# Output products from split operands, with the low part of the normalised queries on GpSimd

## The edit

The output product becomes three float32r passes. For it ScalarE rounds each normalised query chunk (`qn_hi`) and GpSimd subtracts (`qn_lo`), with two buffers for each and for `qn`; the mixing matrices get a high part on ScalarE and a low part on VectorE, in two halves of partitions. On ScalarE, the rounding of the tokens (`x_hi`) and the fill of the rows for the scatter stand behind the chunk loop instead of in it.

```diff
@@ -123,10 +123,11 @@
         k_hi, k_lo = sb("k_hi", [P, TILES, HD], F32R), sb("k_lo", [P, TILES, HD], F32R)
         q_act = sb("q_act", [P, CH, S])
         g_hi, g_lo = sb("g_hi", [P, HD], F32R), sb("g_lo", [P, HD], F32R)
-        mixed = sb("mixed", [P, CH, D])
+        mixed_hi, mixed_lo = sb("mixed_hi", [P, CH, D], F32R), sb("mixed_lo", [P, CH, D], F32R)
         kT = sb("kT", [P, KT_SLOTS, S])
         ksum = sb("ksum", [P, CH])
-        qn = sb("qn", [P, 4, S])
+        qn = sb("qn", [P, 3, S])
+        qn_hi, qn_lo = sb("qn_hi", [P, 2, S], F32R), sb("qn_lo", [P, 2, S], F32R)
         rows = sb("rows", [P, TILES, TOPK, ROW])
         zeros = sb("zeros", [P, BLK // P, ROW])
         warm = sb("warm", [P, 2])
@@ -380,6 +381,10 @@
             pool.wait_ge(xT_h, 1)
             low(xT_lo[:, :], xT_raw[:, 0:S], xT_hi[:, :]).then_inc(xT_l, 1)
             for b in range(B + 2):
+                if 1 <= b <= B:
+                    for c in range(CH):
+                        pool.wait_ge(qn_h, CH * (b - 1) + c + 1)
+                        low(qn_lo[:, c % 2, :], qn[:, c % 2, :], qn_hi[:, c % 2, :]).then_inc(qn_l, 1)
                 if b < B:
                     pool.wait_ge(x_h, b + 1)
                     low(x_lo[:, :, :], x_raw[:, b * TILES:(b + 1) * TILES, :], x_hi[:, :, :]).then_inc(x_l, 1)
@@ -441,8 +446,7 @@
                     if c == 0:
                         pe.wait_ge(xT_l, b + 1)
                         if prev:
-                            pe.wait_ge(m_top, 2 * b - 1)
-                            pe.wait_ge(m_low, 2 * b - 1)
+                            pe.wait_ge(m_low, 4 * b - 2)
                     if c >= 2:
                         pe.wait_ge(kT_done, CH * b + c - 1)
                     at = slice(c * P, (c + 1) * P)
@@ -451,8 +455,7 @@
                 def turn_keys(c):
                     pe.wait_ge(kT_done, CH * b + c + 1)
                     if c == 0 and prev:
-                        pe.wait_ge(m_top, 2 * b)
-                        pe.wait_ge(m_low, 2 * b)
+                        pe.wait_ge(m_low, 4 * b)
                     if c >= 2:
                         pe.wait_ge(k_l, CH * b + c - 1)
                     for t in range(TILES):
@@ -473,11 +476,11 @@
                 def output(c):
                     if c == 0:
-                        pe.wait_ge(m_top, 2 * b)
-                        pe.wait_ge(m_low, 2 * b)
+                        pe.wait_ge(m_low, 4 * b)
                         pe.wait_ge(x1_done, TILES * p)
-                    pe.wait_ge(qn_done, CH * p + c + 1)
-                    mm(psO[:, :], mixed[:, c, :], qn[:, c % 4, :], start=c == 0, stop=c == CH - 1).then_inc(o_pe, 1)
+                    pe.wait_ge(qn_l, CH * p + c + 1)
+                    three(psO[:, :], mixed_hi[:, c, :], mixed_lo[:, c, :], qn_hi[:, c % 2, :], qn_lo[:, c % 2, :],
+                          start=c == 0, stop=c == CH - 1).then_inc(o_pe, 1)
                 def queries(c):
                     if c < 2:
@@ -676,6 +679,12 @@
                         act.wait_ge(g_pe, 2 * b)
                     hi(k_hi[:, :, c * P:(c + 1) * P], bankA[2 + c % 2].rearrange("p (t d) -> p t d", d=P)).then_inc(k_h, 1)
+                def query_hi(c):
+                    act.wait_ge(qn_done, CH * p + c + 1)
+                    if c >= 2:
+                        act.wait_ge(o_pe, CH * p + c - 1)
+                    hi(qn_hi[:, c % 2, :], qn[:, c % 2, :]).then_inc(qn_h, 1)
+
                 def query(c):
                     act.wait_ge(q_pe, CH * b + c + 1)
                     if prev:
@@ -700,19 +709,22 @@
                 if cur:
                     key(0)
-                    if b == 0:
-                        act.wait_ge(in_xr0, 16)
-                    act.wait_ge(g_pe, 2 * b)
-                    hi(x_hi[:, :, :], x_raw[:, b * TILES:(b + 1) * TILES, :]).then_inc(x_h, 1)
                 for c in range(CH):
                     if cur and c + 1 < CH:
                         key(c + 1)
                     if cur:
                         key_hi(c)
+                    if prev:
+                        query_hi(c)
                     if old and c == 3:
                         exponents()
-                    if old and c == 5:
-                        fill()
+                if cur:
+                    if b == 0:
+                        act.wait_ge(in_xr0, 16)
+                    act.wait_ge(g_pe, 2 * b)
+                    hi(x_hi[:, :, :], x_raw[:, b * TILES:(b + 1) * TILES, :]).then_inc(x_h, 1)
+                if old:
+                    fill()
                 if cur:
                     for c in range(CH):
                         query(c)
@@ -737,7 +749,9 @@
                         act.wait_ge(m_pe, 2 * b + h + 1)
                         if h == 0:
                             act.wait_ge(o_pe, CH * b)
-                        hi(mixed[0:DH, h * CH // 2:(h + 1) * CH // 2, :], psA_m[0:DH, h, :, 0, :]).then_inc(m_top, 1)
+                        for a in range(2):
+                            at = slice(a * DH, (a + 1) * DH)
+                            hi(mixed_hi[at, h * CH // 2:(h + 1) * CH // 2, :], psA_m[at, h, :, a, :]).then_inc(m_top, 1)
             for b in range(B + 2):
                 attention(b)
@@ -825,9 +839,9 @@
                 def normalise(c):
                     dve.wait_ge(bc_pe, CH * p + c + 1)
-                    if c >= 4:
-                        dve.wait_ge(o_pe, CH * p + c - 3)
-                    dve.tensor_tensor(qn[:, c % 4, :], q_act[:, c, :], psG[:, c % 2, :], ALU.mult).then_inc(qn_done, 1)
+                    if c >= 2:
+                        dve.wait_ge(qn_l, CH * p + c - 1)
+                    dve.tensor_tensor(qn[:, c % 2, :], q_act[:, c, :], psG[:, c % 2, :], ALU.mult).then_inc(qn_done, 1)
                 def key_lo(c):
                     dve.wait_ge(k_h, CH * b + c + 1)
@@ -910,10 +924,11 @@
                     lo(g_lo[:, cols], psG[:, h, :], g_hi[:, cols]).then_inc(g_l, 1)
                 def mixed_low(h):
-                    dve.wait_ge(m_pe, 2 * b + h + 1)
-                    if h == 0:
-                        dve.wait_ge(o_pe, CH * b)
-                    dve.tensor_copy(mixed[DH:P, h * CH // 2:(h + 1) * CH // 2, :], psA_m[DH:P, h, :, 1, :]).then_inc(m_low, 1)
+                    for a in range(2):
+                        at = slice(a * DH, (a + 1) * DH)
+                        dve.wait_ge(m_top, 4 * b + 2 * h + a + 1)
+                        lo(mixed_lo[at, h * CH // 2:(h + 1) * CH // 2, :], psA_m[at, h, :, a, :],
+                           mixed_hi[at, h * CH // 2:(h + 1) * CH // 2, :]).then_inc(m_low, 1)
                 for c in range(CH):
                     if prev:
```

More of the change, by code:

```diff
@@ L172, in program @@
         woutd = x1[:, 0:2 * CH, :].rearrange("p (c a) d -> p c a d", a=2)
-        zT = qn[:, 3, :]
+        zT = qn[:, 2, :]
         krow = qn[0:1, 1:3, :].rearrange("p a s -> p (a s)")
@@ L215, in program @@
             sem(n) for n in ("kT_pe", "kT_done", "kr_pe", "k_h", "k_l", "q_pe", "q_done", "g_pe", "g_h", "g_l", "m_pe", "m_top", "m_low"))
-        ksum_done, ks_done, n_pe, n_step, qn_done, o_pe, zT_done = (
-            sem(n) for n in ("ksum_done", "ks_done", "n_pe", "n_step", "qn_done", "o_pe", "zT_done"))
+        ksum_done, ks_done, n_pe, n_step, qn_done, qn_h, qn_l, o_pe, zT_done = (
+            sem(n) for n in ("ksum_done", "ks_done", "n_pe", "n_step", "qn_done", "qn_h", "qn_l", "o_pe", "zT_done"))
         z_pe, l_pe, c_pe, st_step, ln_step, x1_done, route, exp_done, scattered, table = (
```

## What the kernel has to compute

```python
q = relu((x @ W_q) @ W_f + b_f)             # per head: 16 heads of 64
k = relu((x @ W_k) @ W_f + b_f);  v = x @ W_v
kv = einsum('bhnd,bhne->bhde', k, v)
out = einsum('bhnd,bhde->bhne', q, kv) / (q . k.sum(tokens) + 1e-6)
x = layernorm(x + out.reshape(B, N, H*D) @ W_out + b_out)
x = layernorm(x + experts(x))               # gate, top 2 of 8, gelu
```

## Where the time went without the edit

| what | before |
|---|---|
| time, median of 3 | 534.68 us |
| time of the profiled execution | 534.56 us |
| span of the profiled execution | 532.6 us |
| TensorE busy | 459.2 us (86%) |
| VectorE busy | 351.4 us (66%) |
| ScalarE busy | 271.3 us (51%) |
| GpSimd busy | 171.1 us (32%) |

### Profiler output for the unedited kernel

The page is one execution under the profiler, slowest core; times in us unless marked ns, Lnnn a source line. Parts: engine busy times, 40 slices in busy tenths (PEclk is TensorE's granted clock), DMA queues, the critical chain, the costliest instruction groups (busy, mean ns, idle before and its releaser), DMA issues.

```text
span 532.6 us, 8955 instructions
## 1 busy us (share of the span) xinstructions
PE 459.2 (86%) x2740; PEld 360.5 (68%) x2740; DVE 351.4 (66%) x967; ACT 271.3 (51%) x532; POOL 171.1 (32%) x168
## 2 busy tenths in 40 slices
PE   4589999999999999999999970079989999999680
PEld 3467777677677776676776640069889999999220
DVE  1375867968878869689688764336556666664075
ACT  2285665666656656655566502045545555554006
POOL 2000001051060240420601404506645566555330
PEclk9799999999999999999999995569999999999995
DMA  8900000010010000100100109376678788882475
GB/s 236 311 16 0 2 1 1 1 36 7 1 42 0 17 25 2 32 10 1 41 0 8 37 0 285 130 239 200 204 216 232 236 234 229 242 243 89 127 189 158
DMA packets 43616, 54.30 MB, mean 102 GB/s; under 512 B 5039, under 2 KB 35124, under 8 KB 43456
## 3 DMA queue, kind: packets, MB, share of 16 engines
q1 hardware_dynamic: 38304, 44.36, 29.1%
q0 software_dynamic: 4544, 8.54, 4.7%
q10 hardware_dynamic: 736, 1.02, 0.5%
HBM read 39.89 MB, written 14.91 MB: 103 GB/s over the span
## 4 chain that ended last, share of the span: by engine, by line
PE 67%; DMA 10%; SPq 6%; issue 6%; ACT 4%; DVE 4%; POOL 2%; ACTq 0%; POOLq 0%; DVEq 0%
PE psO L480 10%; PE psA L412 8%; PE psA L414 8%; PE psA L413 8%; PE psO L611 5%; PE psA L460 5%; PE psS L611 4%; PE psG L412 3%; DMA rows<-expert_rows 3%; PE psG L472 3%; PE psG L520 3%; PE psG L413 3%; PE psG L414 3%; DMA x<-wout 2%; DMA expert_results<-q_act,rows 2%
## 5 line engine op out<-in xcount | busy, mean ns | idle before, releaser
L377 POOL DMA_INDIRECT expert_rows<-rows,pos x64 | 61.8, 966 | 145.1 <-DVE pos L890 122.2
L412 PE MATMUL psA<-xT_hi,wq_hi 128*128 128x256 f32 (+1 forms) x220 | 76.4, 347 | 0.0
L396 POOL DMA_INDIRECT expert_results<-q_act,rows x54 | 56.3, 1043 | 53.9 <-DVE q_act L1010 44.6
L414 PE MATMUL psA<-xT_hi,wq_lo 128*128 128x256 f32 (+1 forms) x220 | 69.7, 317 | 0.0
L413 PE MATMUL psA<-xT_lo,wq_hi 128*128 128x256 f32 (+1 forms) x220 | 69.7, 317 | 0.0
L480 PE MATMUL psO<-qn,mixed 128*128 128x512 f32 x128 | 65.5, 598 | 0.0
L642 ACT ACTIVATE kT<-psA,bf_col 128x512 f32<-128x512 f32 x64 | 44.0, 688 | 32.6 <-PE psA L414 32.3
L642 ACT ACTIVATE q_act<-psA,bf_col 128x512 f32<-128x512 f32 x64 | 43.9, 690 | 23.2 <-PE psA L414 23.0
L830 DVE TENSOR_TENSOR qn<-q_act,psG 128x512 f32<-128x512 f32 x64 | 42.7, 681 | 11.1 <-PE psG L472 11.1
L642 ACT ACTIVATE xT_hi<-psG 128x256 fp32r<-128x256 f32 x39 | 15.0, 385 | 65.7 <-PE psG L589 65.7
L779 DVE TENSOR_TENSOR k_lo<-psA,k_hi 128x512 fp32r<-128x512 f32 x64 | 43.7, 685 | 2.9 <-ACT k_hi L642 2.2
(11 more groups left out here) (184 smaller groups left out, 1018.0 us busy)
## 6 DMA issues: line engine op xcount, KB each, us to landing
xT_raw<-w SPq DMA_DIRECT2D x21, 578.0 KB
x_raw<-w SPq DMA_DIRECT2D x18, 578.0 KB, 4.1
rows<-expert_rows SPq DMA_DIRECT2D x27, 132.0 KB, 2.8
expert_rows<-zeros SPq DMA_DIRECT2D x8, 396.0 KB, 4.4
x_raw<-expert_results SPq DMA_DIRECT2D x8, 256.0 KB, 4.9
xT_raw<-expert_results SPq DMA_DIRECT2D x8, 256.0 KB, 5.3
out<-xT_raw SPq DMA_DIRECT2D x8, 256.0 KB, 2.3
xT_raw<-xT SPq DMA_DIRECT2D x1, 1792.0 KB, 11.2
```

Source lines behind the costliest of these rows:

```text
L377: pool.indirect_dma_start(xs, bass.IndirectOffsetOnAxis(ap=pos[:, j, k:k + 1], axis=0), rows[:, j, k, :], None).then_inc(scattered, 16)
L396: pool.indirect_dma_start(ys, bass.IndirectOffsetOnAxis(ap=xrow[u][:, c, D:D + 1].bitcast(I32), axis=0), yrow[u][:, c, :], None, bounds_ch ...
L412: mm(outp, a_hi, b_hi, start=start, stop=False)
L414: return mm(outp, a_lo, b_hi, start=False, stop=stop)
```

## Expected

TensorE was taken to bound the chunk loop before, with products then waiting on rounding and subtraction. 534.7 + 31.5 (seven batches) + 4.6 (last batch) gave about 571, taken as 569 us, range 556 to 581.

## Timing with the edit

Change in run time: +8.0%.

The changed kernel takes 577.31 us (median of 9 runs, 574.67 to 578.41) against 534.28 us for the kernel before (median of 10 runs, 532.51 to 535.62). The ratio is 1.0803, with a 95% interval of 1.0779 to 1.0827: 43 us slower.

The account below looks back on a forecast made before the run.

Parts of the forecast that it names:

- The slot of the loop: Chunk loop, batches 1 to 7: product starts 2.9 us after its transposes, plus 2.06 us other TensorE work; 2.48 us a slot.
- The sum of a batch: Batches 1 to 7: last product 4.0 us later, mixing matrices 0.5 us; 4.5 us each, 31.5 us in all.
- The last batch: Last batch's chunks, chain uncovered: 1.38 us each with two buffers, after 1.1 us for mixing matrices; about 4.6 us longer.
- The sum: Whole kernel: 534.7 + 31.5 + 4.6, about 571 us; 569 us taken because the walk through chunks is coarse.
- The rival: Chunk loop: lows finished before TensorE reaches each product; 11 us saved less about 4, 528 us; chance of faster 0.04.

## Afterwards

### Why the prediction was right on the mechanism and short on the last batch and the clock

The main cause of the 43 us is that each output product stands in TensorE's in-order program waiting for GpSimd's low part of the normalised queries. The trace puts 30.2 us of TensorE's idle time to that wait. With that subtraction left out the kernel took 540.2 us instead of 577.3; with it kept at work but not waited for, 557.4 us. By the ratios to the kernel before (1.0803, 1.0456, 1.011) about 18 us go with the wait, some 4 us of them through the clock, and 2.6 us of them lie behind attention. As much again comes off only when the subtraction is gone as well: with no wait for it, each of three small VectorE instructions a batch falls beside a subtraction and is held up, 2.5 us in all. In the changed kernel only one of the three does (0.72 us instead of 0.17 us), and it costs nothing there.

**The slot of the loop.** A slot is the time from one output product to the next. The prediction said that a product can start about 2.9 us after the transposes and that TensorE has 2.06 us of other work, so that two slots take 4.96 us. They took 4.87 us. This step held.

**The sum of a batch.** It said 4.0 us for the loop and 0.5 us for the split mixing matrices, 4.5 us a batch. At full clock a batch grew by 4.32 us, from 36.09 to 40.41 us: the loop by 4.12 us, and the rest, in which the wait for the mixing matrices lies, by 0.20 us. That wait was 6.4 us in all, 2.2 us before: 0.6 us more in each of seven batches, of which TensorE made up 0.4 us in the same stretch. This step held too.

**The clock.** The prediction had nothing for it, and this is one of the two terms that are missing. In batches 1, 4 and 7 the granted clock was 0.94 to 0.98 of the upper level over loop and rest, and their passes ran for a while at 0.43 us instead of 0.23 us; the other batches ran at 1.00. That cost 1.54 us in batch 4 (41.95 for 40.41 us), and about 4 us in all. In a loop TensorE was busy 18.05 of 21.86 us, where before it had been busy all of 17.74 us; batch 4 lost the clock right after its last two products had waited 1.39 and 0.17 us. Batch 5 kept it after waits of 1.39 and 0.15 us, and with three buffers it fell in batches 3 and 6, so these waits alone don't say where it falls. But the clock goes with the long waits. Where TensorE's longest wait in batches 1 to 7 was 1.4 to 2.1 us (the changed kernel, three buffers, the subtraction on VectorE), it fell in three, two and six of these batches. Where none was longer than 1.0 us (the product one chunk later, no subtraction, the subtraction not waited for), it stayed at 1.00 in all seven.

**The last batch.** The prediction gave it 4.6 us, with a chunk every 1.38 us; it took 7.4 us, 10.69 to 18.12 us. This is the mis-sized term. The step that missed is the pace: 1.38 us is hardly more than GpSimd's subtraction alone. But with two buffers ScalarE may round a chunk only when the product two chunks back is done, and it waited 7.5 us for that in six places. The chunks came every 1.87 us while the clock was at its lower level (0.43 us a pass, 0.81 granted over the stretch) and every 1.57 us at full clock. With three buffers they came every 1.31 us at full clock, and the stretch took 16.69 us, with the granted clock at 0.90.

**The sum.** 7 times 4.32, 4.2 left over and mostly the clock's, 0.8 in batch 0, 7.4 in the last batch and 1.2 after it, less 0.1, make the 43.7 us of the spans. The prediction added up to 571 us, 36 us more than before, and took 569 us, as its walk through the chunks was coarse; nothing in the runs speaks for these 2 us less. Its range of 556 to 581 us held the 577.3 us by its width: the forecast was 8 us short.

**The rival.** The prediction priced the case in which the product never waits for its low part at 528 us, as 11 us saved on TensorE less 4 us for the mixing matrices. That price was wrong. With no low part to wait for, TensorE's passes the same, the kernel took 540.2 us against 532.9 us before. The saving of 0.17 us a chunk is there in the middle of a loop (2.06 us for a slot of 2.23 us), but the end of the loop gives it back: the last transposes wait for VectorE's low part of the keys (0.56 us), as VectorE is busy 17.4 us of 18.3 us, and the last product waits for its rounding (0.39 us). So the loop took 18.29 us, 17.74 us before. The mixing matrices and the last batch's longer chain (12.67 us without the subtraction, 10.69 us before) stay as costs.

**What else was asked.** More buffers don't help in the loop: with three instead of two it stayed at 21.9 us, and the total was 572.9 us. Issuing the product one chunk later took most of the wait away (30.2 to 8.0 us), but the kernel still took 566.5 us, as VectorE was then held up by the subtractions in three places a batch and the last product of a loop still waited 0.9 us. Putting the subtraction on VectorE was worse, at 601.7 us: it is shorter there (0.68 instead of 1.28 us), but it fills the engine that was nearly full. That the tokens' rounding and the fill of rows were moved was not run by itself; in the trace of the changed kernel ScalarE is done with both 1.7 us (batch 5) before the first query product is ready, so no query product waits for them there; with these moves, the roundings and the split mixing matrices all kept, the kernel without the subtraction was 7 us above the kernel before.

What stays open is what makes the granted clock fall in some batches and not in others with the same instructions and the same waits.

### What to carry to other kernels

Before trading a slow exact product for cheaper passes that need a prepared operand, add up the preparation (here two roundings, one of them for the keys, a subtraction and the handovers, 2.9 us) and compare it with the work that the in-order engine has between two products (2.06 us), not with the 0.17 us that the product saves. If the chain is longer, issue the product further behind, and then look at which engine is next: without the subtraction VectorE had 0.9 us left in a loop of 18.3 us. Work moved to GpSimd is not free for VectorE where VectorE reads two operands from SBUF meanwhile, even if nobody waits for GpSimd's result.

### What the runs showed of the hardware

VectorE's instructions with two operands in SBUF wait for a GpSimd subtraction that is running: 0.17 to 0.19 us became 0.7 to 1.2 us, with ends within 0.1 us of GpSimd's end. Those with one operand in PSUM did not change (0.68 us), nor did the sums over a tile in SBUF (1.21 us). In the chunk loops of the kernel before, GpSimd's subtraction ran beside VectorE instructions with an operand in PSUM, which are not touched, so nothing of it showed there. And TensorE's granted clock can fall amid work that keeps it over 80% busy, with no wait above 1.4 us in the seven loops: in batch 4 its passes then took 0.43 us in place of 0.23 us for about 3 us.
